# Mixture-of-experts tiles on Trainium2: 60 tiles with rows of their own, a ring of 24 rows, registers loaded six tiles ahead

## The edit

The first 60 tiles, instead of 48, have rows of their own; the ring has 24 rows instead of 12, in 8 groups of three, and the loop makes 3 passes of 24 tiles. The expert registers come in two blocks of six on TensorE and VectorE, and a block is loaded while the one before it is in use. The matches of quarters 2 and 3 use one fixed bank. The w1 transposes are ordered anew: five before the first pick, eleven behind the first index list's codes. The order of the tiles' PSUM banks changes, and one wait of tile 4 goes.

```diff
-UNROLL = 12
+UNROLL = 24
-GSLOTS = 4
+GSLOTS = 8
-UNROLLED = 4 * UNROLL
+UNROLLED = 60
+REGS = 6
+PASSES = (NT - REGS - UNROLLED) // UNROLL
...
+        rows += [BIG[:, at + n * D:at + (n + 1) * D] for n in range(GBUF - len(rows))]
...
-        XP = (P[0], P[1], P[2], P[3], P[6], P[7])
+        XP = (P[0], P[1], P[6], P[2], P[3], P[7])
...
-        for part, q in ((range(0, 4), 0), (range(4, 7), 1), (range(7, E), 2), ((), 3)):
+        for part, q in ((range(0, 4), 0), (range(4, 5), 1), (range(5, E), 2), ((), 3)):
...
+        def ring_bank(at):
+            return PR[at % 2] if at < MATCH_AT[2, 0] else PR[0]
+        def ring_before(at):
+            return at - 1 if at <= MATCH_AT[2, 0] else at
...
-            regs = [pe.alloc_register(f"pe_expert{k}") for k in range(UNROLL)]
+            regs = [[pe.alloc_register(f"pe_expert{k}_{j}") for j in range(REGS)] for k in range(2)]
+            def load_experts(block, at):
+                pe.load(regs[block % 2], eid[0:1, bass.ds(at, REGS)])
...
-                elif n == 4:
-                    pe.wait_ge(ring_read, MATCH_AT[NQ - 1, PER_Q - 1] + 1)
...
             def expert_of(n):
-                if n % UNROLL == 0:
-                    last = min(n + UNROLL, NT)
-                    pe.load(regs[0:last - n], eid[0:1, n:last])
+                if n % REGS == 0 and n + REGS < NT:
+                    if n + 2 * REGS > NA:
+                        pe.wait_ge(eid_ready, 2)
+                    load_experts(n // REGS + 1, n + REGS)
...
-            tile_base(1)
-            for m in range(4, 7):
-                w1_transposes(m)
+            w1_transposes(4)
             picks(0)
             pick_transposes(0)
+            tile_experts(1, NA)
             bit_transposes(1)
             matches(1)
-            tile_experts(1, NA)
             picks(1)
             pick_transposes(1)
-            for m in range(7, 10):
-                w1_transposes(m)
             codes(1, P[4], HBA, 2 * QA, 0)
-            for m in range(10, E):
+            load_experts(0, 0)
+            for m in range(5, E):
                 w1_transposes(m)
...
-            with pe.Fori(UNROLLED // UNROLL, NT // UNROLL) as i:
-                pe.load(regs, eid[0:1, bass.ds(i * UNROLL, UNROLL)])
-                for j in range(UNROLL // GG):
+            with pe.Fori(0, PASSES) as i:
+                for j in range(GSLOTS):
...
+                    if j * GG % REGS == 0:
+                        load_experts(j * GG // REGS + 1, n + REGS)
...
+            code_OH(2)
             for b in mine[2 * per:3 * per]:
                 norm2(b)
-            code_OH(2)
...
-            with dve.Fori(UNROLLED // UNROLL, NT // UNROLL) as i:
-                dve.load(regs, eid[0:1, bass.ds(i * UNROLL, UNROLL)])
+            with dve.Fori(0, PASSES) as i:
                 for k in range(UNROLL):
-                    accumulate(i * UNROLL + k, XP[k % len(XP)], k)
+                    n = i * UNROLL + (UNROLLED + k)
+                    if k % REGS == 0:
+                        load_experts(k // REGS + 1, n + REGS)
+                    accumulate(n, XP[k % len(XP)], k)
```

More of the change, by code:

```diff
@@ L64 @@
 BITS = 8
-assert NT % GG == 0 and UNROLL % GBUF == 0 and NT <= 256 and NA <= UNROLLED
+PASSES = (NT - REGS - UNROLLED) // UNROLL
+assert NT % GG == 0 and UNROLL == GBUF and NT <= 256 and NA <= UNROLLED <= B
+assert UNROLLED + PASSES * UNROLL == NT - REGS and UNROLLED % REGS == 0 and UNROLL % (2 * REGS) == 0
 def groups():
@@ L181, in build @@
         GTs = x2T.rearrange("p k b t -> p (k b t)")[:, 0:2 * GG * SLOT].rearrange("p (k n) -> p k n", k=2)
-        G = carve(GBUF - NCHUNK, D)
+        G = carve(4, D)
         st2 = carve(B, 6)
@@ L204, in build @@
         HBB = HBx.rearrange("p (k c n) -> p k c n", k=2, c=NCHUNK)
-        rows = [G[:, n] for n in range(GBUF - NCHUNK)] + [arena[:, at + n * D:at + (n + 1) * D] for n in range(NCHUNK)]
+        rows = [G[:, n] for n in range(4)] + [arena[:, at + n * D:at + (n + 1) * D] for n in range(NCHUNK)]
         cntP = carve(NCHUNK, dt=BF16)
@@ L654, in w1_transposes @@
                 pe.wait_ge(w1_in[m // (E // 2)], 16)
-                pe.wait_ge(ring_read, W1_AT[m] - 1)
+                pe.wait_ge(ring_read, ring_before(W1_AT[m]))
                 for q in range(4):
-                    mm = nc.tensor.transpose(PR[W1_AT[m] % 2][:, q * 128:(q + 1) * 128], w1raw[:, e, q], ident[:])
+                    mm = nc.tensor.transpose(ring_bank(W1_AT[m])[:, q * 128:(q + 1) * 128], w1raw[:, e, q], ident[:])
                 mm.then_inc(ring_mm, 1)
@@ L744, in matches @@
                     at = MATCH_AT[q, a]
-                    pe.wait_ge(ring_read, at - 1)
+                    pe.wait_ge(ring_read, ring_before(at))
                     part = slice(a * OG * BITS, (a + 1) * OG * BITS)
-                    nc.tensor.matmul(PR[at % 2][0:T, :], bitsT[part, :], matchb[part, :],
+                    nc.tensor.matmul(ring_bank(at)[0:T, :], bitsT[part, :], matchb[part, :],
                                      start=True, stop=True).then_inc(ring_mm, 1)
@@ L876, in transposes_of, with expert @@
                              [row_of(n) for n in range(first, first + count)])
-            regs = [pe.alloc_register(f"pe_expert{k}") for k in range(UNROLL)]
-            def expert(n, bank, stat, reg):
-                e = pe.snap(regs[reg], min_val=0, max_val=E - 1)
+            regs = [[pe.alloc_register(f"pe_expert{k}_{j}") for j in range(REGS)] for k in range(2)]
+            def load_experts(block, at):
+                pe.load(regs[block % 2], eid[0:1, bass.ds(at, REGS)])
+            def expert(n, bank, stat, k):
+                e = pe.snap(regs[k // REGS % 2][k % REGS], min_val=0, max_val=E - 1)
                 if not isinstance(n, int) or n >= len(XP):
                     pe.wait_ge(esum_step, n - 5)
-                elif n == 4:
-                    pe.wait_ge(ring_read, MATCH_AT[NQ - 1, PER_Q - 1] + 1)
                 elif n == 5:
@@ L898, in expert_of @@
                 j = n - GROUPS[g][0]
-                expert(n, expert_bank(n), GTs[:, g % 2, j * SLOT:(j + 1) * SLOT], n % UNROLL)
+                expert(n, expert_bank(n), GTs[:, g % 2, j * SLOT:(j + 1) * SLOT], n)
             for q in range(3):
@@ L906, in _ @@
             totals(1, 2 * QA)
-            for m in range(0, 4):
+            for m in range(0, 2):
+                w1_transposes(m)
+            tile_base(1)
+            for m in range(2, 4):
                 w1_transposes(m)
@@ L964, in _ @@
                     mm.then_inc(RT_mm, 1)
-            with pe.Fori(UNROLLED // UNROLL, NT // UNROLL) as i:
-                pe.load(regs, eid[0:1, bass.ds(i * UNROLL, UNROLL)])
-                for j in range(UNROLL // GG):
-                    g = i * (UNROLL // GG) + j
+            with pe.Fori(0, PASSES) as i:
+                for j in range(GSLOTS):
+                    n = i * UNROLL + (UNROLLED + j * GG)
+                    g = i * GSLOTS + (EARLY_GROUPS + j)
                     slot = (j + 1) % GSLOTS
-                    nth = i - UNROLLED // UNROLL + (j + 1) // GSLOTS
-                    g_transposes(g + 1, (gathered[slot], 16 * GG * (nth + 2)), rows[slot * GG:(slot + 1) * GG])
+                    g_transposes(g + 1, (gathered[slot], (i + (j + 1) // GSLOTS) * (16 * GG) + 32 * GG),
+                                 rows[slot * GG:(slot + 1) * GG])
+                    if j * GG % REGS == 0:
+                        load_experts(j * GG // REGS + 1, n + REGS)
                     pe.wait_ge(GT_ready, g + 1)
                     for k in range(GG):
-                        expert(i * UNROLL + j * GG + k, XP[(j * GG + k) % len(XP)],
-                               GTs[:, j % 2, k * SLOT:(k + 1) * SLOT], j * GG + k)
-            for n in range(NT // UNROLL * UNROLL, NT):
+                        at = j * GG + k
+                        expert(n + k, XP[at % len(XP)], GTs[:, (EARLY_GROUPS + j) % 2, k * SLOT:(k + 1) * SLOT], at)
+            for n in range(NT - REGS, NT):
                 g = next(i for i, (first, count) in enumerate(GROUPS) if first <= n < first + count)
@@ L1048, in copy_w1T @@
                     act.wait_ge(match_ok, 1)
-                nc.scalar.copy(w1T[:, e * FF:(e + 1) * FF], PR[W1_AT[m] % 2][:, :]).then_inc(ring_read, 1)
+                nc.scalar.copy(w1T[:, e * FF:(e + 1) * FF], ring_bank(W1_AT[m])[:, :]).then_inc(ring_read, 1)
             def filters(q, k, nth):
@@ L1149, in low_onehots @@
                     nc.scalar.activation(ohl[q % 2][0:T, a * OG:(a + 1) * OG].rearrange("p n s -> p (n s)"),
-                                         PR[MATCH_AT[q, a] % 2][0:T, :], ACT.Relu,
+                                         ring_bank(MATCH_AT[q, a])[0:T, :], ACT.Relu,
                                          bias=below[0:T]).then_inc(ring_read, 1)
@@ L1172, in _ @@
             low_onehots(0)
-            for m in range(4, 7):
-                copy_w1T(m)
+            copy_w1T(4)
             copy_V(0)
```

(26 more changed lines are left out.)

## The program it belongs to

```python
h = _L0_tok_ref(x, kernel)                 # gated recurrence (QRNN) over 64 x 123 steps, 128 channels
h = h + gelu(long_conv(_layernorm(h)))     # filter from A, B, h0
h = h + _L0_ffn_ref(_layernorm(h))         # mixture of experts, below

def _L0_ffn_ref(hidden_states, gate_weight, w1, w2):   # 7872 tokens, E = 16, F = 512
    gate_logits = x @ gate_weight.T
    top_vals, top_idx = jax.lax.top_k(gate_logits, 2)
    routing_w = jax.nn.softmax(top_vals, axis=-1)
    mask = jnp.any(top_idx[:, :, None] == jnp.arange(E)[None, None, :], axis=1)
    h = jax.nn.silu(jnp.einsum('td,efd->tef', x, w1))
    h_sum = jnp.einsum('tef,te->ef', h, mask.astype(h.dtype))
    h_mean = h_sum / jnp.maximum(counts, 1)[:, None]
    y_mean = jnp.einsum('ef,edf->ed', h_mean, w2)
    return jnp.einsum('tk,tkd->td', routing_w, y_mean[top_idx])
```

## Baseline

| what | value |
| --- | --- |
| time, median of 3 runs | 515.33 us (510.82 to 519.64) |
| the profiled execution's own time, and its span | 514.46 us, 512.7 us |
| busy: TensorE, VectorE, ScalarE, GpSimd | 396.3, 312.2, 221.8, 205.1 us |
| gathers (L580): count, mean | 48 into `XN`, 985 ns; 90 into the ring, 943 ns |
| last gather starts; last add of a tile (L1591) starts | 460.65 us; 473.68 us |
| expert multiplies (L888) | 276 instructions, 142.4 us busy |
| adds (L1591) | 138, 94.9 us busy, 89.7 us idle just before them |

### One profiled run, no edit

The page is one execution under the profiler, slowest core; times in us unless marked ns, Lnnn a source line. Parts: engine busy times, 40 slices in busy tenths (PEclk is TensorE's granted clock), DMA queues, the critical chain, the costliest instruction groups (busy, mean ns, idle before and its releaser), DMA issues.

```text
span 512.7 us, 6863 instructions
## 1 busy us (share of the span) xinstructions
PE 396.3 (77%) x1911; PEld 268.2 (52%) x1912; DVE 312.2 (61%) x829; ACT 221.8 (43%) x415; POOL 205.1 (40%) x229
## 2 busy tenths in 40 slices
PE   8999999994998997733003589899888868797982
PEld 7888888883998974611001334344333323343461
DVE  3698888889488997740015356765554435357793
ACT  3334455542333666732003256565544444375310
POOL 2011111113200999677770550006666656660600
PEclk9999999998898995766555599899888888989897
DMA  7207443222208440764110110009111111110038
GB/s 181 62 1 186 123 113 92 74 77 79 75 6 247 112 130 1 284 196 134 52 51 6 31 41 3 0 11 359 47 46 46 42 41 46 46 41 5 0 86 230
DMA packets 52799, 43.62 MB, mean 85 GB/s; under 512 B 20470, under 2 KB 45764, under 8 KB 52516
## 3 DMA queue, kind: packets, MB, share of 16 engines
q1 hardware_dynamic: 48212, 34.11, 23.0%
q0 software_dynamic: 4416, 9.05, 6.2%
q10 hardware_dynamic: 144, 0.13, 0.1%
HBM read 34.86 MB, written 8.42 MB: 84 GB/s over the span
## 4 chain that ended last, share of the span: by engine, by line
PE 41%; issue 36%; DVE 8%; ACT 5%; another core or an unknown queue 4%; POOL 2%; DVEq 1%; POOLq 0%; ACTq 0%
PE P L888 20%; PE P L828 5%; DVE BIG L1591 3%; PE P L866 3%; PE P L665 2%; DVE H L1703 2%; PE P L657 2%; POOL rs L536 2%; PE P L988 2%; PE P L674 1%; ACT XN L1112 1%; PE P L747 1%; ACT arena L1187 1%; PE P L640 1%
## 5 line engine op out<-in xcount | busy, mean ns | idle before, releaser
L1591 DVE TENSOR_TENSOR BIG<-BIG,P 128x512 f32 x138 | 94.9, 688 | 89.7 <-ACT P L1195 45.6
L888 PE MATMUL P<-w1T,arena 128*128 x276 | 142.4, 656 | 7.8 <-DVE BIG L1591 4.3
L580 POOL DMA_INDIRECT arena<-table,arena x90 | 84.9, 943 | 88.3 <-PE P L866 44.6
L1195 ACT ACTIVATE P<-P 128x512 f32<-128x512 f32 x138 | 78.9, 583 | 64.5 <-PE P L888 47.8
L888 PEld LDWEIGHTS P<-w1T,arena 128*128 128x128 f32 x276 | 53.7, 209 | 61.8 <-issue 61.7
L580 POOL DMA_INDIRECT XN<-table,arena x48 | 47.3, 985 | 34.2 <-DVE arena L1581 20.2
L536 POOL TENSOR_TENSOR rs<-ve,mhalf 123x4 f32<-123x4 f32 x16 | 17.9, 1117 | 106.5 <-DVE ve L1265 106.5
L1029 ACT ACTIVATE arena<-P 128x492 f32<-128x492 f32 x48 | 27.8, 582 | 50.5 <-PE P L622 50.5
L622 PE MATMUL P<-xh,wh 128*128 128x498 f32 x144 | 41.9, 399 | 0.1
L622 PE MATMUL P<-xh,wl 128*128 128x498 f32 x144 | 40.5, 390 | 0.0
L622 PE MATMUL P<-xl,wh 128*128 128x498 f32 x144 | 40.4, 388 | 0.0
(11 more groups left out here) (235 smaller groups left out, 617.5 us busy)
## 6 DMA issues: line engine op xcount, KB each, us to landing
arena<-kpad SPq DMA_DIRECT2D x16, 492.0 KB, 4.0
XN<-in_L_ffn_w SPq DMA_DIRECT2D x1, 4096.0 KB
arena<-in_x SPq DMA_DIRECT2D x16, 224.0 KB
table<-XN SPq DMA_DIRECT2D x4, 896.0 KB
out<-H SPq DMA_DIRECT2D x8, 448.0 KB
BIG<-table SPq DMA_DIRECT2D x1, 2048.0 KB
arena<-table,arena POOLq DMA_INDIRECT x90
BIG<-table SPq DMA_DIRECT2D x1, 1024.0 KB
```

Source lines behind the costliest of these rows:

```text
L580: pool.indirect_dma_start(out=row_of(n), out_offset=None, in_=table[0:(QA * QB + 1) * TROW, :] if n < NA else table[:, :], in_offset=bass. ...
L888: nc.tensor.matmul(bank[:, :], stat, w1T[:, bass.ds(e * FF, FF)], start=True, stop=True).then_inc(expert_mm, 1)
L1195: nc.scalar.activation(bank[:, :], bank[:, :], ACT.Silu).then_inc(silu_done, 1)
L1591: v.tensor_tensor(at, at, bank[:, :], ALU.add).then_inc(esum_step, 1)
```

## A guess before measuring

It took a chain over 138 tiles as the bound, 0.97 us a tile on TensorE undisturbed. Tiles behind 48 save 25 to 30 us, earlier gathers some 2, less a few for stalls: about 26 us net, giving 489 us (472 to 510).

## Measured

The kernel now needs 3.4% more time.

The changed kernel is slower: 530.08 us (median of 10 runs, 528.92 to 532.84) against 515.38 us for the kernel before beside it; ratio 1.0335, 95% interval 1.0294 to 1.0377. The profiled execution has a span of 531.2 us, 18.5 us more than the 512.7 us of before.

The account below looks back on a forecast made before the run.

Parts of the forecast that it names:

- The prediction's sum: Tiles behind 48 save 25 to 30 us, gathers start some 2 us earlier, a few us off for stalls: about 26 us net.
- the pauses at every twelfth add: Loop over tiles 48 to 131: VectorE idles 2.8 to 2.9 us before each 12 adds, for register load and jump back.
- 1.03 us a tile: Pace of the 90 tiles behind tile 48 if the pauses mostly vanish: about 93 us instead of 124 us.
- the ring opens near 358 us: Gathers allow the faster loop: from then 54 gathers at 1.25 to 1.45 us end at 426 to 436 us.
- the w1 transposes, moved back, start the gathers 2 us earlier: Ahead of the first gathers: w1 transposes moved behind the first index list let gathers start some 2 us earlier.
- The rival that came true: Beside 38 gathers in a row, code arrives late: two waits cost 30 to 40 us, end near 525 us; chance 0.07.

## Looking back

### Why the prediction was wrong

The main cause: while GpSimd issues gathers one after another, TensorE's signals reach VectorE, ScalarE and GpSimd up to 29 us after TensorE's recorded end (32.5 us in the kernel before), and the change exposes more of the kernel to that. The prediction's sum left this out: it had no term for gathers beside the routing and the first twelve tiles, where 29.8 us were lost, and it took what gathers cost the loop for the price of the loop's code, which the change would remove. With GpSimd made to wait for its gathers after every six, and nothing else changed, the changed kernel takes 484.1 instead of 530.1 us, and the waits of 18.5, 9.1 and 16.4 us in the routing and of 18.7 us in the first tiles are gone.

- **Where the 15 us come from** (18.5 us between the two profiled executions). Two parts lose, one gains. The new order of the w1 transposes puts the start of quarter 2's routing on TensorE (its ranks) behind eleven of those transposes instead of six: their first multiply starts at 218.7 us instead of 214.6, when gathers have run long enough to hold the signals. In the kernel before, quarter 2 had its last routing multiplies (its picks) done by 223.7 us and only its last copy was late, by 5.8 us; it was quarter 3 that was held. The first add comes 10.4 us later; with the old order back and the rest of the change kept it comes at 293.0 us, as before, and the time is 521.1 us. The second part is the longer run of gathers beside the first twelve tiles: 38 instead of 14, the first 26 of them without a pause, so those tiles take 36.8 instead of 17.4 us. With the pause in the second list alone they take 13.4 us, though the routing is as late as ever. Against these 29.8 us stand 12.0 us that the later tiles gain.

- **That the pauses at every twelfth add are the register load and the jump back.** This step failed, though not in what the pauses are: the trace of before has a load of twelve registers, 2.73 us long, in each of them. What failed is the price. I took the loop's whole 16 us for 12 tiles as that of its code and expected 1.03 us a tile from tile 48 on, 93 us instead of 124 (the 349.7 us from which those 124 start stands in none of the rows that it names; from the add of tile 48 to the last add it is 120.6 us). But with the same loads the kernel before needs 13.5 us for 12 tiles between tiles 24 and 48, where hardly a gather runs, so 2.5 of the 16.0 us were no load. The adds of tiles 48 to 137 came down from 120.6 to 111.0 us only. Without the gathers of tiles 84 to 137, with the same jumps and loads, tiles 60 to 137 take 81.1 instead of 98.3 us: the gathers beside the loop cost 17 us of its 98. The pace of 1.03 us was nearly reached in that run, 1.05 us a tile, but by taking the gathers away and not the loads. The trace of before had it: in the loop, mostly every thirteen us, GpSimd and ScalarE go on within 0.25 us of each other, because both wait for the same transposes, recorded as done 4 to 5 us earlier. That is no code of either engine.

- **What the registers are worth.** Between tiles 24 and 48, when the changed kernel doesn't gather and the kernel before only in the last 7 us, 24 adds take 26.9 us before and 25.5 us after. A load of twelve registers takes VectorE 2.73 us and one of six 1.40 us, 0.23 us a register either way, and VectorE still idles 1.05 us at every sixth add: asking ahead moves the load, and little of it vanishes. The Trainium skill (Runtime: NRT & Kernel Launch, section Instruction fetch mechanics) gives some 200 ns for each register that is loaded; the trace comes near it.

- **That the ring opens near 358 us, and 54 gathers follow at 1.25 to 1.45 us each.** The pace was a little above that range (385.8 to 465.7 us for 53 steps, 1.51 us with stops, 1.25 without), but the ring opened at 385.8 us, since the first tiles had started late and stood still. A deeper ring moved gathers forward, to a place where they run beside the first tiles, and there they cost more than they had cost in the loop: the same gathers paced as before gave the first tiles 13 us back and took 8 us from the tiles behind tile 60.

- **That the w1 transposes, moved back, start the gathers 2 us earlier.** They started 0.5 us later (210.28 against 209.77). VectorE had the list ready no sooner than 209.0 us, and GpSimd's own normalising ran until 210.1 us.

- **The rival that came true had a chance of 0.07 and the wrong mechanism.** I saw VectorE idle 22.46 us as gathers ended (it went on at 267.55 us, just before the last of them was issued at 267.92), named the right condition (gathers in a row beside straight code) and a fitting time (525 us), and put it down to code that arrives late. That the time fitted was luck. The waits speak against code: the trace has the signals themselves late (in the changed kernel at 245.74 and 255.55 us, and VectorE goes on 0.02 us later), VectorE ran what didn't depend on TensorE at full pace between two long waits, GpSimd and ScalarE go on together on one signal, and the pause changes no code of ScalarE, VectorE or TensorE and removes the waits. What should have raised the chance was on the page already: the change puts 24 more gathers ahead of the one long pause of the gathers (41.7 us), in which the kernel before ran its tiles with no late signal that shows.

- **What the change is worth without this fault.** With the pause in both, the kernel before takes 485.7 us (ratio 0.9407, 0.9324 to 0.949) and the changed one 484.1 us (0.9446, 0.9404 to 0.9489). Rows, ring, registers and order together make no difference that these runs can tell; both kernels then go at about the pace of the paused gathers, 1.50 us a tile from tile 60 on, so this pair can't show what rows and registers would be worth if gathers were faster.

Left open: how the signals are held. The profile shows only that they come late. In the Trainium skill (Perfetto Trace Analysis, section Summary: the profiler window per engine type) the recorded end of a TensorE instruction is an estimate, and the travel of its signal isn't in the profile; the trace agrees in that the late stretch shows up as idle time that ends by "remote". With the gathers paused the recorded ends fit (0.04 us to VectorE's start). But whether TensorE's writes or only its signals are late under gathers can't be told here. Nor was it tried whether a pause of another kind, or after more or fewer gathers than six, does the same.

### What to carry to other kernels

When two engines go on at the same moment after waits that the profile can't name, look up which signal both wait for, and compare its sender's recorded end: a gap of microseconds, here 4 to 32 us, points to a late signal and not to late work on the engines that wait. Before gathers are moved ahead, look at what runs beside them: here the tiles ran undisturbed while GpSimd stood idle for the ring, and a short wait for landing after every six gathers was worth 30 us or more to either kernel. A slow loop need not owe all of its time to the pause that recurs with its pass; taking out the traffic beside it tells how much it does.

### What the runs showed of the hardware

- In these kernels a run of indirect gathers issued by GpSimd at 1.25 us each delays TensorE's signals to the other engines: prompt for the first seven to ten gathers, then late by 2 to 32.5 us, at times released one in 4.9 us (ScalarE's steps at 315.93, 320.83 and 325.73 us). Signals from VectorE and ScalarE were not seen late: TensorE's L720 started 0.05 us after the VectorE copy that it waits for.
- The last of the held signals came through 3.1 and 5.4 us after GpSimd had stopped (stopped at 330.3, ScalarE on at 333.43; stopped at 250.2, VectorE on at 255.57). Others came while it went on gathering (245.74 us).
- A load of expert registers took VectorE 0.23 us a register, in blocks of six (1.40 us) and of twelve (2.73 us).
- Six gathers of 64 KB had landed 2.2 to 2.5 us after the end of GpSimd's record of the last one, in most pauses; the first pause of the run took 6.49 us. By the Trainium skill (DMA: Bandwidth & Descriptors, section Anatomy of one DMA — SWDGE (gpsimd) path) a transfer of 64 KB takes 2.0 + 65,536 / 436,000 = 2.15 us, an estimate from its formula. Most pauses come near it; counted from the start of that last record, 0.94 us earlier, they are some 3.2 us.
